# A fourth picked group in a field-interaction kernel, and one pick block to a pair

**Trace summary.** One profiled execution on the slowest core, in us unless ns is written; L12 is line 12 of the kernel. 1 busy time (PEld: TensorE's weight loads), 2 busy tenths in 40 slices (PEclk: granted clock), 3 DMA queues, 4 the chain that ended last, 5 costly groups with the idle time before them and its releaser, 6 DMA issues.

```text
span 653.9 us, 10878 instructions
## 1 busy us (share of the span) xinstructions
PE 617.1 (94%) x4544; PEld 184.4 (28%) x4544; DVE 534.9 (82%) x550; ACT 186.6 (29%) x178; POOL 433.1 (66%) x453
## 2 busy tenths in 40 slices
PE   2689798999999999999999999999999999999977
PEld 1222231232232232232223332232223232222232
DVE  6869587889987878988978887988977988998920
ACT  3223360450400830900640641820550010000012
POOL 6777777777777777777777777777777777700000
PEclk9999798899998999999999999999998999999968
DMA  7880010010010010010020010000001001000000
GB/s 215 207 252 14 13 46 14 14 47 14 14 49 14 14 47 15 13 46 15 14 48 14 14 47 14 13 14 13 15 15 16 14 15 15 14 3 0 1 3 0
DMA packets 21963, 22.29 MB, mean 34 GB/s; under 512 B 11110, under 2 KB 19174, under 8 KB 21658
## 3 DMA queue, kind: packets, MB, share of 16 engines
q0 software_dynamic: 14368, 7.42, 7.5%
q1 hardware_dynamic: 5426, 14.05, 6.9%
q10 hardware_dynamic: 2120, 0.14, 0.2%
HBM read 21.61 MB, written 0.06 MB: 33 GB/s over the span
## 4 chain that ended last, share of the span: by engine, by line
PE 76%; POOL 12%; issue 5%; ACT 3%; DVE 3%; DMA 1%; ACTq 0%; SPq 0%; DVEq 0%
PE t_ps L603 28%; PE h_ps L618 25%; POOL x_rows L259 12%; PE side_ps L582 6%; PE t_ps L608 5%; PE side_ps L641 4%; DVE u L445 2%; PE side_ps L638 2%; PE t_ps L641 1%; ACT hot L345 1%; ACT hot L351 1%; PE t_ps L638 1%; PE side_ps L645 1%; PE side_ps L631 1%; PE side_ps L630 1%
## 5 line engine op out<-in xcount | busy, mean ns | idle before, releaser
L259 POOL DMA_INDIRECT x_rows<-in_table,index x448 | 432.2, 965 | 138.6 <-issue 136.2
L445 DVE TENSOR_TENSOR u<-t_ps,x_cols 128x1024 f32<-128x1024 f32 x400 | 464.8, 1214 | 69.8 <-PE t_ps L603 59.2
L603 PE MATMUL t_ps<-x_cols,w_sb 32*128 32x512 f32 x1440 | 244.8, 649 | 8.5 <-DVE u L445 7.6
L618 PE MATMUL h_ps<-u,dw 128*16 128x512 f32 x1600 | 223.2, 606 | 0.0
L603 PEld LDWEIGHTS t_ps<-x_cols,w_sb 32*128 32x128 f32 x1440 | 79.6, 185 | 177.9 <-issue 123.6
L345 ACT ACTIVATE hot<-wide,iota_sb 128x1024 bf16<-128x1024 f16 x72 | 78.4, 1135 | 79.3 <-PE side_ps L582 76.4
L582 PE MATMUL side_ps<-hot,parts 128*32 128x512 bf16 x1152 | 75.9, 400 | 20.1 <-DVE hot L504 18.2
L618 PEld LDWEIGHTS h_ps<-u,dw 128*16 128x16 f32 x1600 | 35.1, 95 | 130.3 <-issue 102.4
L351 ACT ACTIVATE hot<-hot 128x2048 bf16<-128x2048 bf16 x36 | 68.8, 1911 | 1.1
L504 DVE TENSOR_SCALAR hot<-wide,iota_sb 128x2048 bf16<-128x2048 f16 x60 | 45.5, 772 | 7.5 <-PE side_ps L582 7.5
L582 PEld LDWEIGHTS side_ps<-hot,parts 128*32 128x32 bf16 x1152 | 27.0, 99 | 79.0 <-issue 31.4
(11 more groups left out here) (54 smaller groups left out, 100.9 us busy)
## 6 DMA issues: line engine op xcount, KB each, us to landing
x_rows<-in_table,index POOLq DMA_INDIRECT x448, 2.4
wide<-wide_scratch SPq DMA_DIRECT2D x12, 512.0 KB
x_rows<-in_pick_tables SPq DMA_DIRECT2D x3, 512.0 KB, 5.4
dw<-in_dense_w SPq DMA_DIRECT2D x4, 336.0 KB, 10.5
w_sb<-in_w_pairs SPq DMA_DIRECT2D x1, 1216.0 KB
w_sb<-in_w_pairs SPq DMA_DIRECT2D x1, 960.0 KB, 16.2
w_sb<-in_w_pairs SPq DMA_DIRECT2D x1, 704.0 KB, 10.0
w_sb<-in_w SPq DMA_DIRECT2D x1, 512.0 KB
```

The source lines that it names most:

```text
L259: pool.indirect_dma_start(x_rows[:, ring_of(c, s), n, :], None, table, bass.IndirectOffsetOnAxis(ap=index[:, s - PG, c, n:n + 1], axis=0), ...
L445: nc.vector.tensor_tensor(u[:, n % U_RING], t_ps[:, n % T_RING], x_cols[:, g:g + 1, :].to_broadcast([128, 2, CB]), ALU.mult).then_inc(u_ok, 1)
L603: last = nc.tensor.matmul(t_ps[:, n % T_RING, i, :], w_sb[rows, at:at + ROW], x_cols[rows, x_of(c, a), :], start=True, stop=True)
L618: last = nc.tensor.matmul(h_ps[32 * r:32 * r + DENSE, :], dw[:, 4 * p + r, :], u[:, n % U_RING, i, :], start=p == 0, stop=p == NP - 1)
```

**Timings so far.**

| what | value |
| --- | --- |
| time, median of 3 (lowest, highest) | 654.3 us (652.34, 656.66) |
| the profiled execution's own time | 656.9 us |
| its span | 653.9 us |
| TensorE busy (page) | 617.1 us, 94% |
| VectorE busy | 534.9 us, 82% |
| ScalarE busy | 186.6 us, 29% |
| GpSimd busy | 433.1 us, 66% |
| multiply of half a pair on VectorE, line 445 | x400, mean 1214 ns |
| one-hot tile on VectorE, line 504 | x60, mean 772 ns |
| second pass of a one-hot tile on ScalarE, line 351 | x36, mean 1911 ns |
| sums of a chunk copied out, line 359: start of the first, second and last | 189.8, 341.04, 623.9 us |

**Reference program.**

```python
e = jnp.stack([tbl_f[ids[:, f]] for f in range(40)], axis=1)   # 2048 rows, 40 fields, 32 wide
t = jnp.einsum('bpe,pef->bpf', e[:, idx_i, :], W)              # 780 pairs of fields, W[p] is 32x32
p = jnp.einsum('bpf,bpf->bp', t, e[:, idx_j, :])
h = p @ dense_w + dense_b                                      # dense_w is 780x16
z = (h - mean(h)) * rsqrt(var(h) + 1e-3) * gamma + beta
h = concatenate([z, dense_ctx], axis=1)                        # 32 wide
h = maximum(h @ W_top1 + b_top1, 0)                            # 512
h = maximum(h @ W_top2 + b_top2, 0)                            # 256
y = h @ W_top3
```

**Change tried.** Fields 4, 5, 7 and 8 (1,250 rows; 10 blocks) become a fourth picked group, and six groups are gathered. The order of groups mixes the kinds: picked, picked, gathered, picked, gathered, picked, then four gathered. Picks stand one block to a pair, in other places in chunk 0 than in the later ones; some pairs near the end take two. The layers' and the layer norm's places move, and a tile's first ScalarE pass is one operation instead of two.

```diff
+KINDS = "PPGPGPGGGG"
+PICK_S = [s for s in range(GROUPS) if KINDS[s] == "P"]
+GATHER_S = [s for s in range(GROUPS) if KINDS[s] == "G"]
-PICKED = ((2, 3, 12, 17), (19, 24, 32, 33), (34, 35, 36, 37))
+PICKED = ((2, 3, 12, 17), (19, 24, 32, 33), (34, 35, 36, 37), (4, 5, 7, 8))
...
+PICK_V = [8, 8, 8, 10]
...
-COLS_AT = {FIRST[s] - 3: s for s in range(PG, GROUPS)}
-PICK_AT = {11: (0, 0), 12: (0, 1), 13: (0, 2), 14: (0, 3), 26: (1, 0), 27: (1, 1), 29: (1, 2), 30: (1, 3),
-           44: (2, 0), 45: (2, 1), 47: (2, 2), 48: (2, 3)}
-OWN_PICKS = {0: [(2, 0), (2, 1)], 1: [(2, 2), (2, 3)]}
+COLS_AT = {FIRST[s] - 3 if FIRST[s] >= 3 else NP - 3: s for s in GATHER_S}
+PIECES = [(g, v) for g in range(PG) for v in range(PICK_V[g])]
+PICK_PAIRS = [11 + n + n // 8 for n in range(len(PIECES))]
+LATER_PICK_PAIRS = [*range(3, 11), *range(26, 42), 42, 43, 44, 44, 45, 46, 46, 47, 48, 49]
+OWN_PICKS = {0: [(2, 0), (2, 1)], 1: [(2, 2), (2, 3), (2, 4)], 2: [(2, 5), (2, 6), (2, 7)],
+             4: [(3, 0), (3, 1)], 5: [(3, 2), (3, 3)], 6: [(3, 4), (3, 5)], 7: [(3, 6), (3, 7)], 8: [(3, 8), (3, 9)]}
...
-MLP_PLACES = ((2,), (15,), (16,), (17,), (18,), (19,), (20, 21, 22, 23), (36, 37, 38, 39), (41, 42))
+MLP_PLACES = ((2,), (12,), (13,), (14,), (15,), (16,), (17, 18, 19, 20), (21, 22, 23, 24), (25,))
-LN_AT = {3 + n + (1 if n > ROOT_OP else 0): n for n in range(LN_OPS)}
-ROOT_AT = 3 + ROOT_OP + 1
+LN_AT = {3: (0, 1), 4: (2, 3), 5: (4, 5), 7: (6,), 8: (7,), 9: (8,), 10: (9,)}
+ROOT_AT = 6
...
             load_wide(0, 2)
+            load_table(3)
+            load_wide(0, 3)
             load_w(1)
...
-                for half in (0, 1):
-                    if v >= PICK_V[g][2 * half]:
-                        continue
-                    column = v + (8 if PICK_V[g][2 * half] == 10 else 0)
-                    op = nc.scalar.activation(hot[:, n % HOT_RING, 2 * half:2 * half + 2, :],
-                                              wide[:, (c * PG + g) % 2, 2 * half:2 * half + 2, :], ACT.Square,
-                                              bias=iota_sb[:, 1, column:column + 1])
-                op.then_inc(hot_square, 1)
+                nc.scalar.activation(hot[:, n % HOT_RING, :, :], wide[:, (c * PG + g) % 2, :, :], ACT.Square,
+                                     bias=iota_sb[:, 1, iota_of(g, v):iota_of(g, v) + 1]).then_inc(hot_square, 1)
...
+            split_rest(3, 0)
+            split_rest(3, 1)
+            split_low(3, 0)
+            split_low(3, 1)
+            for s in GATHER_S:
+                if FIRST[s] < 3:
+                    cols(0, s)
...
                     if p in COLS_AT:
-                        cols(c, COLS_AT[p])
+                        s = COLS_AT[p]
+                        if FIRST[s] > p:
+                            cols(c, s)
+                        elif c + 1 < CHUNKS:
+                            cols(c + 1, s)
+                    for g, v in picks_at(c, p + HOT_LEAD + 1):
+                        if by_vector(c + 1, v):
+                            hots(c + 1, g, v)
```

More of the change, by code:

```diff
@@ L22 @@
 ROW = SLOTS * EMB
+KINDS = "PPGPGPGGGG"
+PICK_S = [s for s in range(GROUPS) if KINDS[s] == "P"]
+GATHER_S = [s for s in range(GROUPS) if KINDS[s] == "G"]
 PICK_P = 128
-PICKED = ((2, 3, 12, 17), (19, 24, 32, 33), (34, 35, 36, 37))
[L27 to L33, removed]
+PICKED = ((2, 3, 12, 17), (19, 24, 32, 33), (34, 35, 36, 37), (4, 5, 7, 8))
+PG, GG = len(PICK_S), len(GATHER_S)
+GATHERED = (38, 39, 9, 10, 13, 15, 16, 18, 25, 26, 31, 0, 11, 20, 21, 23, 29, 1, 6, 14, 22, 27, 28, 30)
+FIELD_AT = [f for s in range(GROUPS) for f in
+            (PICKED[PICK_S.index(s)] if s in PICK_S else GATHERED[SLOTS * GATHER_S.index(s):SLOTS * GATHER_S.index(s) + SLOTS])]
+PICK_V = [8, 8, 8, 10]
+STAGE_AT = [sum(PICK_V[:g]) * SLOTS * EMB for g in range(PG + 1)]
 PARTS = 3
@@ L65, with picks_at @@
 TURNS = CB // 32
-COLS_AT = {FIRST[s] - 3: s for s in range(PG, GROUPS)}
-PICK_AT = {11: (0, 0), 12: (0, 1), 13: (0, 2), 14: (0, 3), 26: (1, 0), 27: (1, 1), 29: (1, 2), 30: (1, 3),
-           44: (2, 0), 45: (2, 1), 47: (2, 2), 48: (2, 3)}
-PIECES = list(PICK_AT.values())
-OWN_PICKS = {0: [(2, 0), (2, 1)], 1: [(2, 2), (2, 3)]}
-OWN_HOTS = {(0, 0): [(2, 0)], (0, 1): [(2, 1)], (1, 0): [(2, 2)], (1, 1): [(2, 3)]}
+COLS_AT = {FIRST[s] - 3 if FIRST[s] >= 3 else NP - 3: s for s in GATHER_S}
+PIECES = [(g, v) for g in range(PG) for v in range(PICK_V[g])]
+PICK_PAIRS = [11 + n + n // 8 for n in range(len(PIECES))]
+LATER_PICK_PAIRS = [*range(3, 11), *range(26, 42), 42, 43, 44, 44, 45, 46, 46, 47, 48, 49]
+PICK_AT = [{}, {}]
+for _n, _piece in enumerate(PIECES):
+    PICK_AT[0].setdefault(PICK_PAIRS[_n], []).append(_piece)
+    PICK_AT[1].setdefault(LATER_PICK_PAIRS[_n], []).append(_piece)
+OWN_PICKS = {0: [(2, 0), (2, 1)], 1: [(2, 2), (2, 3), (2, 4)], 2: [(2, 5), (2, 6), (2, 7)],
+             4: [(3, 0), (3, 1)], 5: [(3, 2), (3, 3)], 6: [(3, 4), (3, 5)], 7: [(3, 6), (3, 7)], 8: [(3, 8), (3, 9)]}
 DW_EARLY = 4 * 8
-def piece_blocks(g, k):
-    return [v for v in (2 * k, 2 * k + 1) if v < max(PICK_V[g])]
+def picks_at(c, p):
+    return PICK_AT[min(c, 1)].get(p, []) if c + 1 < CHUNKS else []
 MLP_KINDS = [("rows", 0), ("turn", 0)] + [("layer1", m) for m in range(M1)] + [("layer2", m) for m in range(M2)] \
@@ L84 @@
 MLP_STEPS = len(MLP_KINDS)
-MLP_PLACES = ((2,), (15,), (16,), (17,), (18,), (19,), (20, 21, 22, 23), (36, 37, 38, 39), (41, 42))
+MLP_PLACES = ((2,), (12,), (13,), (14,), (15,), (16,), (17, 18, 19, 20), (21, 22, 23, 24), (25,))
 MLP_NEEDS = {"turn": 0, "layer1": 1, "layer2": 1 + M1, "layer3": MLP_STEPS - 2}
 LN_OPS, ROOT_OP = 10, 5
-LN_AT = {3 + n + (1 if n > ROOT_OP else 0): n for n in range(LN_OPS)}
-ROOT_AT = 3 + ROOT_OP + 1
+LN_AT = {3: (0, 1), 4: (2, 3), 5: (4, 5), 7: (6,), 8: (7,), 9: (8,), 10: (9,)}
+ROOT_AT = 6
 def block_no(c, g, v):
-    at = [(gg, vv) for gg, k in PIECES for vv in piece_blocks(gg, k)]
-    return c * len(at) + at.index((g, v))
-BLOCKS = sum(len(piece_blocks(*piece)) for piece in PIECES)
+    return c * BLOCKS + PIECES.index((g, v))
+BLOCKS = len(PIECES)
 def by_vector(c, v):
@@ L109, in hots_made @@
     first = min(n, BLOCKS)
-    rest = [by_vector(1, vv) for gg, k in PIECES for vv in piece_blocks(gg, k)]
+    rest = [by_vector(1, vv) for gg, vv in PIECES]
     later = sum(rest[i % BLOCKS] == vector for i in range(max(n - BLOCKS, 0)))
@@ L120, in side_uses @@
             if c == 0 and p in OWN_PICKS:
-                out += [("pick", 0, g) for g, k in OWN_PICKS[p] if k == 0]
+                out += [("pick", 0, g) for g, v in OWN_PICKS[p] if v == 0]
             if c > 0:
                 out += [("mlp", c - 1, n) for n, places in enumerate(MLP_PLACES) if places[0] == p]
-            if c + 1 < CHUNKS and p in PICK_AT and PICK_AT[p][1] == 0:
-                out.append(("pick", c + 1, PICK_AT[p][0]))
+            out += [("pick", c + 1, g) for g, v in picks_at(c, p) if v == 0]
     return out
@@ L140, in sem @@
             return ctx.enter_context(nc.semaphore(name))
-        index = sb("index", [128, GROUPS - PG, CHUNKS, TURNS], I32)
-        base = sb("base", [128, GROUPS - PG])
+        index = sb("index", [128, GG, CHUNKS, TURNS], I32)
+        base = sb("base", [128, GG])
         x_rows = sb("x_rows", [128, X_RING, TURNS, EMB])
@@ L146, in tower @@
         w_sb = sb("w_sb", [128, W_COLS])
-        parts = [sb(f"parts{g}", [PICK_P, PARTS, V_SUM[g] * EMB], BF16) for g in range(PG)]
+        parts = [sb(f"parts{g}", [PICK_P, PARTS, STAGE_AT[g + 1] - STAGE_AT[g]], BF16) for g in range(PG)]
         wide = sb("wide", [PICK_P, 2, SLOTS, CB], FP16)
@@ L194, in tower @@
         index_in = [sem(f"index_in{i}") for i in range(2)]
-        gathered = [[sem(f"gathered{i}_{s}") for s in range(PG, GROUPS)] for i in range(2)]
+        gathered = [[sem(f"gathered{i}_{s}") for s in GATHER_S] for i in range(2)]
         ids_cast, iota_in = sem("ids_cast"), sem("iota_in")
@@ L223, in group_no @@
         def group_no(c, s):
-            return c * PG + s + 1 if s < PG else c * (GROUPS - PG) + s - PG + 1
+            return c * PG + PICK_S.index(s) + 1 if s in PICK_S else c * GG + GATHER_S.index(s) + 1
         def group_ok(s):
-            return pick_ok if s < PG else cols_ok
+            return pick_ok if s in PICK_S else cols_ok
         def mlp_no(c, n):
@@ L233, in half_of, with iota_of @@
         def half_of(g, half):
-            cut = V_AT[g][2] * EMB
-            return slice(half * cut, cut if half == 0 else V_SUM[g] * EMB)
+            cut = (STAGE_AT[g + 1] - STAGE_AT[g]) // 2
+            return slice(half * cut, (half + 1) * cut)
+        def iota_of(g, v):
+            return v + (8 if PICK_V[g] == 10 else 0)
         def x_of(c, s):
@@ L246, in _ @@
             for c in range(CHUNKS):
-                for s in range(PG, GROUPS):
-                    if (c, s) == (0, PG):
+                for j, s in enumerate(GATHER_S):
+                    if (c, j) == (0, 0):
                         pool.wait_ge(index_ok, 1)
```

(111 more changed lines are left out.)

**Estimate beforehand.** VectorE and TensorE were taken to set the pace in turn. Savings of 12 us in chunk 0, 2 x 5 in the middle chunks and 1 in the last made 23 us off 654.3: 632 us, 8 in 10 between 620 and 646.

**Effect.** New time over old: 1.0244, so slower.

The changed kernel takes 672.64 us (median of 4 runs, 666.35 to 678.65) against 654.7 us (4 runs on the same chip): a ratio of 1.0244, 95% interval 1.0156 to 1.0331. It is slower, by 1.6 to 3.3%, where 632 us was forecast.

A forecast was written before the change was run, and what follows sets the result against it.

The forecast's parts named there:

- net gain of 12 us: Chunk 0: ended gather waits and spread picks, less added splits and tiles, were to take 12 us off.
- four splits and ten more one-hot tiles, 3 + 7 us, of which 7 exposed: Chunk 0, VectorE: added work of about 3 + 7 us, of which 7 us counted as lengthening the time.
- The gather waits of 3.11 and 3.32 us: Chunk 0: two waits for gathered rows, to end because one less gather comes before the last ones.
- 12 us back from starved pairs: Chunk 0: spreading its 34 picks and starting group 2 without picks should bring some 12 us more back.
- forecast at 2.69 us: Middle chunks: a pair with one block takes 1.08 + 0.96 + 0.65 us on TensorE, 0.40 over VectorE's pace.
- 5 us a chunk: Each of the two middle chunks, chunk 1 being 151.2 us before, was to become 5 us shorter.
- some 4 were to come from the transposes: Middle chunks: transposes, some 4 us a chunk, would now mostly fall where TensorE sets the pace.
- bare pair: A pair with nothing beside it, said to go at VectorE's pace, 2.29 us.
- The rival named in the forecast: Whole kernel: TensorE, busy 94%, bound throughout; 40 added blocks add 26 us, giving 680 us; any slower result had chance 0.06.

**Why the prediction was wrong.**

The change adds a fourth picked group, so that in chunk 0 two groups (18 blocks) are picked in pairs 0 to 8 instead of one group (8 blocks) in pairs 0 and 1; 632 us was forecast and 672.64 us measured. (A pair is one of the 50 steps of a chunk; a block is one one-hot tile of VectorE and the 12 matmuls of TensorE that use it, its pick.)

- **The main cause, and the step that failed.** The forecast gave chunk 0 a net gain of 12 us, after charging its new own picks (made in chunk 0 for chunk 0 itself) by their work: four splits and ten more one-hot tiles, 3 + 7 us, of which 7 exposed. The step that failed is this price: it counted the work of the added tiles and left out the wait that they cause. The own picks cost far more, because VectorE makes each tile behind a multiply of the pair whose picks need it, and TensorE's order puts these picks in front of the sums and of the next products. So tile, pick, sums, products and multiply follow one another, 6.6 to 9.0 us a pair. With the tiles made one pair earlier, and nothing else changed, such a pair took 3.83 us and the nine pairs 34.2 instead of 66.5 us; the kernel took 644.91 us instead of 672.64, 27.7 us less. With ten of the 18 blocks in two pairs instead of five, and the tiles still made late, it took 661.94 us. The VectorE timeline of the kernel before, 0 to 150 us, had shown two such pairs, 0 and 1, and the start of pair 2:

```profile
29.71 1.23 DVE L445 TENSOR_TENSOR u<-t_ps,x_cols 128x1024 f32<-128x1024 f32 x1 [2.96 <-PE t_ps L603]
...
37.65 1.22 DVE L445 TENSOR_TENSOR u<-t_ps,x_cols 128x1024 f32<-128x1024 f32 x1 [2.82 <-PE t_ps L608]
...
45.62 9.17 DVE L445 TENSOR_TENSOR u<-t_ps,x_cols 128x1024 f32<-128x1024 f32 x8 [2.23 <-PE t_ps L603]
```

They took from 29.71 to 45.62 us, 8 us each, with VectorE idle for 2.82 and 2.23 us in front of the next multiplies. It was not read as a price per pair.
- **Why two such pairs had been free.** With the tiles of the kernel before made one pair earlier too, its time stayed (654.56 us, ratio 1.0001): a later wait for gathered rows grew from 3.11 to 9.34 us. The change took one gathered group away from the front, and with it that cover: in its trace, with the tiles late or early, no transpose of gathered rows waits.
- **The rest of chunk 0 came near in its net.** The gather waits of 3.11 and 3.32 us did go. With the tiles made one pair earlier, the sums of chunk 0 are copied at 179.55 us, 10.3 us before the 189.8 of the kernel before; the forecast had said 12. Its single terms, such as 12 us back from starved pairs and 7 exposed, were not measured one by one, so part of this may be luck.
- **Middle chunks: the pace of a pair with one block was right, the total too good.** Such a pair was forecast at 2.69 us (products, one block of 0.65 us, sums), and the starts below are 2.69 us apart. But 5 us a chunk were forecast, and chunk 1 gave 2.7 us and chunk 2 lost 0.3. These two differ by where a short stretch of the lower clock fell, behind the short matmuls of 16 columns that begin the layers of the chunk before. The granted clock was 0.50 from 196.4 to 199.8 us in the kernel before (chunk 1) and from 365.8 to 369.2 us in the changed one (chunk 2), and 1.00 at the same place of the other two chunks. By the starts of the multiplies, pairs 0 to 2 took 11.2 and 11.6 us with it, 9.6 (before) and 10.0 us (after) without. Leaving these 1.6 us out, each middle chunk gained about 1.2 us. The sums at this place in the changed kernel, in chunk 1 and in chunk 2:

```profile
217.46 1.05 PE L616 MATMUL h_ps<-u,dw 128*16 128x512 f32 x8
...
366.12 1.91 PE L616 MATMUL h_ps<-u,dw 128*16 128x512 f32 x8
```

The missing 3.8 us can be read from rows; no run tried them. First, of the 5 us some 4 were to come from the transposes, as they would now mostly fall where TensorE sets the pace. In the kernel before most of them did so already. Its VectorE timeline, 245 to 400 us, has one in chunk 1:

```profile
300.12 2.35 DVE L445 TENSOR_TENSOR u<-t_ps,x_cols 128x1024 f32<-128x1024 f32 x2 [0.90 <-PE t_ps L603]
302.39 0.70 DVE L450 STREAM_TRANSPOSE x_cols<-x_rows 128x512 f32<-128x512 f32 x1
303.23 2.36 DVE L445 TENSOR_TENSOR u<-t_ps,x_cols 128x1024 f32<-128x1024 f32 x2
306.34 2.35 DVE L445 TENSOR_TENSOR u<-t_ps,x_cols 128x1024 f32<-128x1024 f32 x2 [0.75 <-PE t_ps L603]
```

The pair with the transpose takes 3.11 us, and so does the next one without it. By the same reading only two of the seven transposes of a chunk, behind pairs 5 and 9, cost time there, so that at most 1.4 us could be won and not some 4. Second, the forecast left out that the products of a "diag" pair take longer. The timeline of TensorE, 362 to 400 us of the changed kernel:

```profile
371.24 1.14 PE L601 MATMUL t_ps<-x_cols,w_sb 32*128 32x512 f32 x8
372.31 0.83 PE L586 MATMUL side_ps<-hot,parts 128*32 128x512 bf16 x12
372.97 1.03 PE L616 MATMUL h_ps<-u,dw 128*16 128x512 f32 x8
373.93 1.14 PE L601 MATMUL t_ps<-x_cols,w_sb 32*128 32x512 f32 x8
...
379.69 1.99 PE L606 MATMUL t_ps<-x_cols,w_sb 64*128 64x512 f32 x8
381.60 0.83 PE L586 MATMUL side_ps<-hot,parts 128*32 128x512 bf16 x12
```

A "diag" pair has 64-row products that take 1.91 us to the next start instead of 1.07. Three such pairs (7, 31 and 49) now have a pick beside them, 2.5 us a chunk by this row; but in the kernel before pairs 31 and 49 already took 2.90 us without a pick, 0.6 over a bare pair, so some 1.3 us of it is new. The two together, 2.6 and 1.3 us, come to about the 3.8. In the Trainium skill, "TensorEngine Tiling (Array Packing)", section "Theoretical Speedup", a small dimension of up to 64 allows up to 2x, of up to 32 up to 4x; the trace agrees with the step between the two, with 1.91 us for the four 64-row products of a pair and 1.07 us for its four 32-row ones.
- **The rival named in the forecast** was that TensorE is bound throughout, so that 40 added blocks of 0.65 us come on top: 680 us. The measured time lies near it, but by another way. With the tiles made one pair earlier the changed kernel has all 40 blocks and takes 644.91 us, 9.4 us less than the 654.27 us of the kernel before. Its two middle chunks are 0.3 and 0.5 us longer than before with 20 blocks added, 13 us by that price, so the blocks were nearly paid for by waits that they filled.

Why an order alone can do this is seen in the changed kernel's rows: the sums at 86.74 us had their inputs from pair 6's multiplies, the last of which began at 75.07 us, and stood behind the pick at 86.08, which waited 1.01 us for its tile. The Trainium skill, "PSUM — Partial Sum Buffer", section "Engine vs sequencer instructions", says that matmuls start and complete in program order and that VectorE's queue is strict FIFO; by that rule neither engine could pass over the waiting instruction, and the trace agrees.

**What to carry to other kernels.**

Where two engines feed each other in a loop, place each side product at least one step ahead of the instruction that needs it, and check it in the first pass too, where the steady state's lead often does not exist: here 18 tiles made a pair too late cost 27.7 us. Price work added to such a place by the pass through the loop, not by its own duration. A loop that seems free may only be covered by a later wait, so when a change takes that wait away, look again at what it was covering.

**What the hardware showed beside this.**

TensorE's granted clock made the ring dearer, that is, the round of tile, pick, sums, products and multiply in chunk 0. In the changed kernel it was 0.67 from 60 to 80 us, a mix of its two levels of 1.2 and 2.4 GHz, after waits of up to 2 us in each pair, and the sums of a pair took 1.9 us where they take 1.03 at the full clock; from pair 7 to pair 8, with the sums at the full clock, the round took 6.6 us, and from pair 5 to pair 6, with slow sums, 8.2. With the tiles made one pair earlier, and so the waits gone, the clock was 1.00 from 30 to 110 us. The ring made the time scatter, too: at a mean granted clock of 0.974, 0.964 and 0.959 the changed kernel took 666.35, 670.94 and 674.35 us, while with the early tiles all four executions, at 0.976 to 0.979, took 643.41 to 645.23 us. The Trainium skill, "TensorE: Matmul & The Clock Gate", section "What's actually happening", has an idle TensorE at 1.2 GHz and a busy one at 2.4 GHz; the trace agrees in the ring. Behind the matmuls of 16 columns that begin a chunk's layers, though, the clock stood at 0.50 from 365.8 to 369.2 us with TensorE busy on record all the time.
